# Expert blocks listed in two parts, the first after six of eight batches, and two exponent operands moved from GpSimd to VectorE

## The chip, the cores and the metric

One core of a Trainium2 chip runs the whole kernel. Engines are named as the profile does: PE (TensorE), DVE (VectorE), ACT (ScalarE), POOL (GpSimd), SP (SyncE, which here only starts DMAs). The metric is the device time of one execution in microseconds; the median of several runs counts.

## The reference

x is [8, 512, 256] float32: B = 8 batches of S = 512 tokens with H = 256 features. Two layers are added to x:

```
...
du_dt = zX[:, :, None] * lap_x + zY[:, :, None] * lap_y + zR[:, :, None] * y * (1.0 - y)
...
logits = x @ router_weight
top_vals, top_idx = jax.lax.top_k(logits, K)
scores = jax.nn.softmax(top_vals, axis=-1)
w = jnp.zeros((T, E), x.dtype).at[jnp.arange(T)[:, None], top_idx].set(scores)
gu = jnp.einsum('th,ehf->tef', x, gate_up_proj) + gate_up_proj_bias
...
down = jnp.einsum('tei,eih->teh', act, down_proj) + down_proj_bias
out = jnp.einsum('te,teh->th', w, down)
...
x = x + _L0_ffn_ref(_L0_cond_ref(x, condB_zX[:, None], condB_zY[:, None], condB_zR[:, None], 1, 1), ...)
x = x + _L1_ffn_ref(_L1_cond_ref(x, L1_cond_W1, L1_cond_b1, L1_cond_v, itok_B_0_2), ...)
```

The first layer takes a diffusion step of x (lap_x along the features, lap_y along the tokens), then sends each of the 4096 tokens to the K = 2 of E = 8 experts that its router picks. The second pools x with a masked softmax over the tokens of a batch and passes the result through a product in fp8.

## The kernel before, in words

**Phase A** runs `straight(B, 2, step_a)` on PE, DVE and ACT: one step for each batch. Per batch n, ACT rounds x (`x_hi`), sets `flow` to the reaction term and copies `uT`. PE makes the two differences: `pair` (L824, L825, along the features, banks 2 and 3) and `lap` (L837 to L844, along the tokens, banks 0 and 1); `u_transposed` (L854) and `route` (L863) then make the logits of the batch before, `ranks` (L869 to L871) counts for every token how many before it chose the same expert. DVE multiplies `flow` (L1157), makes the low part of the next x (L1150), adds `pair` (L1166) and `lap` (L1174) into `flow`, which sets `u_ready`, and then does `best_two` of the batch before (L1197 to L1222, top two experts of each token) and, in the first `EARLY` = 4 steps, the `split` of one expert's weights (L1184, L1185). `slots_of` (L1226 to L1230) turns ranks into rows of `regions`, a tensor in HBM with one region of `CAP` rows per expert. In step n DVE does `slots_of(n - 2)` ahead of pair, and `best_two(n - 1)` behind lap. POOL waits for `u_ready` and `slots_set` and scatters each batch with 8 indirect DMAs (L561), two choices by four tiles of 128 tokens. `flow` has FS = 4 buffers; ACT waits for a buffer's scatters before it writes it again.

**Behind the loop** DVE does slots of batch 6, `best_two` of batch 7, one split, slots of batch 7, then the list of the NB = 71 blocks of 128 rows (L1241 to L1259): from the totals of each expert it works out the expert of each block (`block_expert`, `experts_ready`) and its row in `regions` (`block_row`, `addresses_ready`); then the splits of the last three experts and the weights `tok_w` of the two choices. An expert's last block is filled up with a pad.

**SP** stores 8 pads behind the regions' ends (L473), waits for all scatters and pads, loads the rows of blocks 0 to 7 (L484), waits for `rowT_lo_ready`, starts eight loads of constants, and loads the other rows as buffers come free.

**The expert stage** takes the blocks in pairs: PE transposes the rows (L889), ACT rounds them (`rowT_hi`), DVE makes `rowT_lo` (L1274), PE does gate and up with three products of high and low parts (L898), and so on to POOL's scatter of the results (L581). ACT's first `rowT_hi` stands behind a wait for `tok_w` (`odds_step` 2).

**Pooling** begins after DVE has set the low parts of four tables (L1465 to L1471, `lo_set`). POOL then makes `gaps_rhs` for the 8 batches (L594), and PE's `exponents` (L1007) for batch n wait for the n-th of them.

Of the kernel before, what the change touches and what calls it, by code (L numbers as in the profile page):

```python
# [25 lines left out]
ALU = mybir.AluOpType  # L26
# [8 lines left out]
P = 128  # L35
# [44 lines left out]
def adaln_ffn_kernel(nc, x, zx, zy, zr, kinds, router_w, gate_up_w, gate_up_b, down_w, down_b,  # L80
# [26 lines left out]
    CAP = T + P  # L107
    NOWHERE = float(2 * 2 * T)
# [13 lines left out]
    with ExitStack() as ctx:  # L122
# [16 lines left out]
        with ExitStack() as ab:  # L139
# [11 lines left out]
            slot_dst = sb("slot_dst", [P, NB], U32)  # L151
            with ExitStack() as a:
# [28 lines left out]
                slots = sb("slots", [P, B, 2, TB], U32)  # L181
# [3 lines left out]
                pad_row = sb("pad_row", [P, W])  # L185
                pads_at = sb("pads_at", [1, E], I32)
                ends = sb("ends", [P, 5, E])
# [5 lines left out]
                blk_past = uT[:].rearrange("p k s -> p (k s)")[:, 0:NB * E].rearrange("p (n e) -> p n e", e=E)  # L193
                blk_at = sb("blk_at", [P, NB])
# [123 lines left out]
        totals_psum = sem("totals_psum")  # L318
# [95 lines left out]
        total_bank = bank[0][:, 0:E]  # L414
# [6 lines left out]
        EARLY = 4  # L421
# [3 lines left out]
        POOL_TABLES, DECAY_CLEAR = 9, 10  # L425
        score_bank = bank[6][:, 0:R]
# [8 lines left out]
        def _(sp):  # L435
# [35 lines left out]
            for e in range(E):  # L471
                at = sp.value_load(pads_at[0:1, e:e + 1], min_val=0, max_val=E * CAP - P)
                sp.dma_start(regions[ds(at, P), :], pad_row[:]).then_inc(pads_stored, 16)  # L473
# [14 lines left out]
            sp.wait_ge(rowT_lo_ready, 1)  # L488
# [11 lines left out]
            for n in range(UNROLL, NB):  # L500
                load_rows(n)
# [24 lines left out]
        def _(pool):  # L526
# [76 lines left out]
            pool.wait_ge(lo_set, 4)  # L603
            for n in range(B):
                spread_gaps(n)
# [209 lines left out]
        def _(pe):  # L815

            def step_a(n, s, k):
# [9 lines left out]
                if n >= 2:  # L827
                    ranks(n - 2)
# [17 lines left out]
                if n >= 1:  # L846
                    route(n - 1)

# [28 lines left out]
            ranks(B - 2)  # L877
# [3 lines left out]
            pe.matmul(total_bank, ones_b[:], so_far[:, (B - 1) % 2, :, TB], start=True, stop=True).then_inc(totals_psum, 1)  # L881
# [122 lines left out]
            def exponents(n, kind):  # L1004
                pe.wait_ge(spread_ready, n + 1)
# [66 lines left out]
            pe.wait_ge(lo_set, 4)  # L1072
# [37 lines left out]
        def _(dve):  # L1110
# [43 lines left out]
            def step_a(n, s, k):  # L1154
# [8 lines left out]
                dve.wait_ge(flow_step, 2 * n + 1)  # L1163
                for g in range(2):
                    ug = u[:, 2 * g:2 * g + 2, :]
                    op = dve.scalar_tensor_tensor(out=ug, in0=pair[g][:].rearrange("p (t h) -> p t h", h=H),  # L1166
                                                  scalar=zs[:, ZX, ds(n)], in1=ug, op0=ALU.mult, op1=ALU.add)
                    op.then_inc(flow_step if g == 0 else pair_read, 1)
                dve.wait_ge(flow_step, 2 * n + 2)
                dve.wait_ge(pair_read, n + 1)  # L1170
                dve.wait_ge(lap_ready, 2 * n + 2)
                for g in range(2):
                    ug = u[:, 2 * g:2 * g + 2, :]
                    op = dve.scalar_tensor_tensor(out=ug, in0=lap[g][:].rearrange("p (t h) -> p t h", h=H),  # L1174
# [409 lines left out]
```

## Time and profile before

| | us |
|---|---|
| median of 3 runs | 499.33 (498.02 to 505.71) |
| the profiled execution | 502.93 |
| its span | 501.2 |
| phase A to the first gate_up product | 34.2 to 153.1 |
| expert stage | 153.1 to 361.6 |
| picking and adding up | 361.6 to 416.4 |
| pooling and fp8 product | 416.4 to 501.2 |

PE is busy for 370.1 us of the span, DVE 342.7, ACT 212.1 and POOL 169.8. The boundaries of stages are starts of instructions in the trace. 1.7 us lie outside the span. "Remote" in a wait means that the profile found no instruction of this core that released it. A row of the timeline holds start, duration, engine, line, operation, tiles, shape and count; in brackets the idle time ahead of it and its releaser. PEclk is the granted TensorE clock as a share of 2.4 GHz.

### The profile page before, as it was taken

What the parts mean: (1) busy time and instruction counts of PE and PEld (TensorE: products, weight loads), DVE (VectorE), ACT (ScalarE), POOL (GpSimd) and SP (SyncE); (2) the same over time, 40 slices, a digit from 0 to 9 for tenths busy, and PEclk for the clock granted to TensorE, in tenths of its full rate; (3) what the DMA queues carried; (4) which work ended last, traced back from release to release, by engine and by line L of the source; (5) the groups of instructions that cost most, each with busy time, mean ns of one, the idle gap of its engine ahead of it and who ended that gap; (6) DMA issues with size and microseconds to landing.
All of it is one profiled execution on the core that took longest, in us unless ns stands there. A gap on an engine that the chain in (4) does not pass through costs nothing.

```text
span 501.2 us, 8309 instructions
## 1 busy us (share of the span) xinstructions
PE 370.1 (74%) x2221; PEld 308.0 (61%) x2221; DVE 342.7 (68%) x838; ACT 212.1 (42%) x364; POOL 169.8 (34%) x188
## 2 busy tenths in 40 slices
PE   1987848262008999998889999999619876798862
PEld 1876637162006888887778788888514444787761
DVE  6799456350924888877777787877569944677883
ACT  4740524010002444433334344443326545599972
POOL 4027737465540234333333333433420007011221
PEclk9978659565556999999999999999958996799995
DMA  6969212122324332333222223311089800014536
GB/s 213 364 223 337 108 46 111 67 90 90 112 92 102 107 110 89 99 93 103 84 88 96 89 77 99 105 60 44 35 316 352 297 2 0 1 22 64 83 46 124
DMA packets 41325, 58.13 MB, mean 116 GB/s; under 512 B 6462, under 2 KB 30914, under 8 KB 41154
## 3 DMA queue, kind: packets, MB, share of 16 engines
q1 hardware_dynamic: 31106, 36.62, 23.1%
q0 software_dynamic: 10176, 20.98, 13.9%
q8 instruction: 21, 0.34, 0.3%
q14 instruction: 22, 0.18, 0.1%
HBM read 31.15 MB, written 27.34 MB: 117 GB/s over the span
## 4 chain that ended last, share of the span: by engine, by line
PE 33%; DVE 20%; issue 18%; another core or an unknown queue 7%; ACT 7%; POOL 5%; DVEq 3%; DMA 3%; SPq 0%; POOLq 0%; ACTq 0%
PE gu_banks L898 13%; PE bank L898 7%; POOL regions L561 4%; DVE gu_sum L1286 3%; DVEq L1284 2%; PE bank L926 2%; PE bank L889 2%; DVE lift L1507 2%; DMA regions<-flow,slots 2%; DVE act L1303 2%; DVE actT_lo L1309 2%; ACT rowT_hi L662 2%; PE bank L935 1%; ACT scaled L760 1%
## 5 line engine op out<-in xcount | busy, mean ns | idle before, releaser
L581 POOL DMA_INDIRECT y_rows<-outs,slot_dst x71 | 70.0, 986 | 145.6 <-ACT outs L680 130.9
L561 POOL DMA_INDIRECT regions<-flow,slots x64 | 69.0, 1079 | 67.3 <-DVE slots L1230 49.3
L898 PE MATMUL gu_banks<-gu_hi,rowT_hi 128*128 x142 | 60.2, 424 | 1.6 <-DVE rowT_lo L1274 1.6
L898 PE MATMUL gu_banks<-gu_lo,rowT_hi 128*128 x142 | 56.8, 400 | 0.0
L898 PE MATMUL gu_banks<-gu_hi,rowT_lo 128*128 x142 | 56.8, 400 | 0.0
L1286 DVE TENSOR_TENSOR gu_sum<-gu_banks,gu_bias 128x512 f32<-128x512 f32 x71 | 48.3, 687 | 10.7 <-issue 1.1
L1274 DVE TENSOR_TENSOR rowT_lo<-bank,rowT_hi 128x512 fp32r<-128x512 f32 (+1 forms) x37 | 24.8, 670 | 42.4 <-ACT rowT_hi L662 42.4
L667 ACT ACTIVATE gelu<-gate 128x512 f32<-128x512 f32 (+1 forms) x37 | 22.8, 616 | 51.4 <-DVE gate L1294 46.9
L898 PE MATMUL bank<-dn_hi,actT_hi 128*128 x142 | 40.2, 283 | 0.0
L898 PE MATMUL bank<-dn_lo,actT_hi 128*128 x142 | 40.1, 282 | 0.0
L898 PE MATMUL bank<-dn_hi,actT_lo 128*128 x142 | 39.8, 280 | 0.0
L672 ACT ACTIVATE actT_hi<-bank 128x512 fp32r<-128x512 f32 (+1 forms) x37 | 21.5, 582 | 42.5 <-PE bank L926 42.5
L889 PE MATMUL bank<-ident,rows 128*128 128x128 f32 x142 | 22.4, 280 | 22.8 <-DMA rows<-regions 22.8
L889 PEld LDWEIGHTS bank<-ident,rows 128*128 128x128 f32 x142 | 18.4, 145 | 28.0 <-issue 23.1
L680 ACT ACTIVATE outs<-bank 128x512 f32<-128x512 f32 (+1 forms) x37 | 21.5, 582 | 26.1 <-PE bank L898 25.5
L1411 DVE SCALAR_TENSOR_TENSOR X<-picks,tok_w,X 128x256 f32<-128x256 f32 x64 | 27.3, 478 | 5.9 <-DMA picks<-y_rows 5.3
L898 PEld LDWEIGHTS gu_banks<-gu_lo,rowT_hi 128*128 128x128 f32 x142 | 27.2, 192 | 6.4
L898 PEld LDWEIGHTS gu_banks<-gu_hi,rowT_hi 128*128 128x128 f32 x142 | 27.4, 193 | 5.3 <-issue 2.0
L662 ACT ACTIVATE rowT_hi<-bank 128x512 fp32r<-128x512 f32 (+1 forms) x37 | 20.9, 564 | 21.3 <-PE bank L889 21.3
L935 PE MATMUL bank<-dn_bias,ones 128*128 x71 | 23.3, 328 | 8.7 <-issue 5.0
L1309 DVE TENSOR_TENSOR actT_lo<-bank,actT_hi 128x512 fp32r<-128x512 f32 (+1 forms) x37 | 24.7, 667 | 7.3 <-issue 3.8
L898 PEld LDWEIGHTS gu_banks<-gu_hi,rowT_lo 128*128 128x128 f32 x142 | 27.4, 193 | 3.3
(295 smaller groups left out, 975.1 us busy)
## 6 DMA issues: line engine op xcount, KB each, us to landing
rows<-regions SPq DMA_DIRECT2D x71, 136.0 KB
picks<-y_rows SPq DMA_DIRECT2D x16, 512.0 KB, 7.2
X<-in_x SPq DMA_DIRECT2D x8, 512.0 KB, 8.2
gu_lo<-in_L_ffn_gate_up_proj SPq DMA_DIRECT2D x8, 512.0 KB, 8.3
out<-X SPq DMA_DIRECT2D x7, 512.0 KB, 6.5
out<-ffn_sum POOLq DMA_DIRECT2D x7, 512.0 KB, 5.6
dn_lo<-in_L_ffn_down_proj SPq DMA_DIRECT2D x8, 256.0 KB, 8.5
gu_bias<-_L_ffn_gate_up_proj_bias SPq DMA_DIRECT2D x1, 2048.0 KB
```

Source lines behind the costliest of these rows:

```text
L561: pool.indirect_dma_start(out=regions, out_offset=bass.IndirectOffsetOnAxis(ap=slots[:, n, c, t:t + 1], axis=0), in_=flow[:, n % FS, t, :] ...
L581: pool.indirect_dma_start(out=y_rows, out_offset=bass.IndirectOffsetOnAxis(ap=slot_dst[:, m:m + 1], axis=0), in_=outs[:, m % UNROLL, :], i ...
L662: a.activation(rowT_hi[:, g % 2, 0:cols], bank[4][:, 0:cols], ACT.Copy).then_inc(rowT_hi_ready, 1)
L667: a.activation(gelu[:, 0:cols], gate[:, 0:cols], ACT.Gelu_apprx_sigmoid).then_inc(gelu_ready, 1)
L672: a.activation(actT_hi[:, 0:cols], bank[5][:, 0:cols], ACT.Copy).then_inc(actT_hi_ready, 1)
L889: mm = pe.transpose(bank[4][:, (i * KH + half) * P:(i * KH + half + 1) * P], rows[:, n % UNROLL, half * P:(half + 1) * P], ident[:])
L898: mm = pe.matmul(acc, left[:, cols], right[:, ds(expert), part, :].rearrange("p e f -> p (e f)"), start=(not begun and part == 0 and left ...
L935: pe.matmul(acc, ones2[:], dn_bias[:, ds(expert), :].rearrange("r e h -> r (e h)"), start=True, stop=False)
L1274: dve.tensor_tensor(rowT_lo[:, g % 2, 0:cols], bank[4][:, 0:cols], rowT_hi[:, g % 2, 0:cols].bitcast(F32), ALU.subtract).then_inc(rowT_lo_ ...
L1286: dve.tensor_tensor(gu_sum[:, :, i * I:(i + 1) * I].unsqueeze(1), gu_banks[:, 2 * (g % 2) + i].rearrange("p (o i two) -> p o two i", o=1, ...
L1309: dve.tensor_tensor(actT_lo[:, 0:cols], bank[5][:, 0:cols], actT_hi[:, 0:cols].bitcast(F32), ALU.subtract).then_inc(actT_lo_ready, 1)
L1411: op = dve.scalar_tensor_tensor(out=X[:, n * TB + t, 0:H], in0=picks[:, s, t, c, :], scalar=tok_w[:, c, n * TB + t:n * TB + t + 1], in1=X[ ...
```

## The change

1. DVE's step n now does flow, x_low of the next batch, `split(n - 1)`, `best_two(n - 1)`, then adds pair in one instruction over both banks, does `slots_of(n - 1)`, and adds lap in one instruction. `best_two` and `slots_of` stand ahead of `u_ready(n)`, and slots come one step earlier. PE's `ranks(n - 1)` stands behind `route(n - 1)`.
2. The list of blocks is made in two parts. `first_blocks`, after step CUT = 6, uses the totals of six batches: FIRST_NB = (2 · 6 · 512 − 8 · 127) // 128 = 40 blocks that are full by then. `late_blocks`, behind the slots of batch 7, lists the other 31. `ranks` makes the totals at n = 5 and n = 7.
3. SP loads the rows of blocks 0 to 7 once the scatters of six batches, the first pad and both laps of batch 7 are done; then come the 8 pads, rows 8 to 15, the wait for all scatters, the constants, rows 16 to 39, and behind the pads and the late list rows 40 to 70.
4. `slots`, `pad_row` and `pads_at` live longer, `blk_past` has its own tile, and a tile that nothing uses keeps `flow` clear of the next phase's tiles.
5. In the pooling, DVE makes `gaps_rhs` of the first two batches behind its four low parts; POOL makes the other six after that.

```diff
+    CUT = B - 2
+    FIRST_NB = (2 * CUT * S - E * (P - 1)) // P
...
             sp.wait_ge(addresses_ready, 1)
-            for e in range(E):
...
-            sp.wait_ge(addresses_ready, 2)
-            for s in range(FS):
-                sp.wait_ge(scattered[s], 16 * 2 * TB * (B // FS))
-            sp.wait_ge(pads_stored, 16 * (E + 1))
+            for n in range(CUT):
+                if n + FS >= CUT:
+                    sp.wait_ge(scattered[n % FS], 16 * 2 * TB * (n // FS + 1))
+            sp.wait_ge(pads_stored, 16)
+            sp.wait_ge(lap_ready, 2 * B)
...
             for n in range(UNROLL):
                 load_rows(n)
-            sp.wait_ge(rowT_lo_ready, 1)
+            sp.wait_ge(addresses_ready, 2)
+            for e in range(E):
+                at = sp.value_load(pads_at[0:1, e:e + 1], min_val=0, max_val=E * CAP - P)
+                sp.dma_start(regions[ds(at, P), :], pad_row[:]).then_inc(pads_stored, 16)
+            for n in range(UNROLL, 2 * UNROLL):
+                load_rows(n)
+            for s in range(FS):
+                sp.wait_ge(scattered[s], 16 * 2 * TB * (B // FS))
...
-            for n in range(UNROLL, NB):
+            for n in range(2 * UNROLL, FIRST_NB):
+                load_rows(n)
+            sp.wait_ge(pads_stored, 16 * (E + 1))
+            sp.wait_ge(addresses_ready, 3)
+            for n in range(FIRST_NB, NB):
                 load_rows(n)
...
-            pool.wait_ge(lo_set, 4)
-            for n in range(B):
+            pool.wait_ge(lo_set, LO_PARTS + OWN_GAPS)
+            for n in range(OWN_GAPS, B):
                 spread_gaps(n)
...
-                if n >= 2:
-                    ranks(n - 2)
                 if n >= 1:
                     u_transposed(n - 1)
...
                 if n >= 1:
                     route(n - 1)
+                    ranks(n - 1)
...
                 pe.wait_ge(so_far_ready, n + 1)
+                if n == CUT - 1 or n == B - 1:
+                    pe.matmul(total_bank[n % 2], ones_b[:], so_far[:, n % 2, :, TB], start=True, stop=True)
...
                 if n + 1 < B:
                     x_low(n + 1)
-                if n >= 2:
-                    slots_of(n - 2)
+                if n >= 1:
+                    split(n - 1)
+                    best_two(n - 1)
                 dve.wait_ge(pair_psum, 2 * n + 2)
...
+                if n >= 1:
+                    slots_of(n - 1)
                 dve.wait_ge(pair_read, n + 1)
                 dve.wait_ge(lap_ready, 2 * n + 2)
...
-                if n >= 1:
-                    best_two(n - 1)
-                if n < EARLY:
-                    split(n)
+                if n == CUT:
+                    first_blocks()
...
+            def first_blocks():
+                dve.memset(ends_of(ONE), 1.0)
+                dve.wait_ge(ranks_psum, CUT)
...
+                blocks_from(0, FIRST_NB)
+                dve.tensor_copy(block_row[:, 0:FIRST_NB], blk_at[0:1]).then_inc(addresses_ready, 1)
...
+            def late_blocks():
+                dve.wait_ge(ranks_psum, B)
...
+                blocks_from(FIRST_NB, LATE_NB)
...
             straight(B, 2, step_a)
-            slots_of(B - 2)
+            split(B - 1)
             best_two(B - 1)
-            split(EARLY)
             slots_of(B - 1)
...
+            late_blocks()
...
+            for n in range(OWN_GAPS):
+                dve.tensor_tensor(gaps_rhs[:, n], max_rhs[:].bitcast(F32).unsqueeze(1).broadcast_to([P, TB, P]),
...
```

On DVE, in the middle of phase A, the kernel before has slots, then pair (L1166), lap (L1174), then the copy that opens `best_two`:

```order
L1226 TENSOR_TENSOR placed<-pick,bank 128x64
L1229 TENSOR_REDUCE slots_f<-placed 128x8
L1230 CAST slots<-slots_f 128x8
L1166 SCALAR_TENSOR_TENSOR flow<-gu_banks,zs,flow 128x2x256 x2
L1174 SCALAR_TENSOR_TENSOR flow<-gu_banks,zs,flow 128x2x256 x2
L1197 COPY logits<-bank 128x32
L1200 MAX best<-logits 128x8 x4
```

The changed kernel at the same place, from the end of `best_two` over pair (L1180) and lap (L1186) to the next `best_two`:

```order
L1231 COPY chosen_by<-so_far 128x8
L1180 SCALAR_TENSOR_TENSOR flow<-gu_banks,zs,flow 128x4x256
L1235 TENSOR_TENSOR placed<-pick,bank 128x64
L1238 TENSOR_REDUCE slots_f<-placed 128x8
L1239 CAST slots<-slots_f 128x8
L1186 SCALAR_TENSOR_TENSOR flow<-gu_banks,zs,flow 128x4x256
L1172 TENSOR_TENSOR flow<-flow,X 128x4x256
L1165 TENSOR_TENSOR x_lo<-X,x_hi 128x4x256
L1166 TENSOR_TENSOR x_lo<-X,x_hi 128x4x2
L1193 TENSOR_TENSOR gu_lo<-gu_lo,gu_hi 128x1024
L1194 TENSOR_TENSOR dn_lo<-dn_lo,dn_hi 128x512
L1206 COPY logits<-bank 128x32
```

The copy of the logits has moved from directly behind lap to behind the flow product, x_low and the split of the next step; slots stand between pair and lap, of the batch whose `best_two` ran just ahead.

On PE, in the same loop, the kernel before has the ranks of an older batch between the last pair product and the transposes:

```order
L825 MATMUL gu_banks<-x_lo,diff 128x512
L869 MATMUL bank<-chosen_by,above 128x32
L870 MATMUL bank<-so_far,ones_b 128x32
L871 MATMUL bank<-base_b,ones_b 128x32
L854 MATMUL bank<-ident,flow 128x128 x8
L837 MATMUL gu_banks<-x_hi,diff 128x512
```

The changed kernel has them behind lap (L853, L855) and route (L875), ahead of the next pair (L837):

```order
L853 MATMUL gu_banks<-x_lo,diff 128x256 x2
L855 MATMUL gu_banks<-x_lo,diff 128x512
L875 MATMUL bank<-router_sb,uT 128x8 x8
L883 MATMUL bank<-chosen_by,above 128x32
L884 MATMUL bank<-so_far,ones_b 128x32
L885 MATMUL bank<-base_b,ones_b 128x32
L837 MATMUL gu_banks<-x_hi,diff 128x512
```

PE now waits for DVE's `so_far` after the route, before it begins the next pair.

## Rows read from the trace of the kernel before

**Rows 1.** Busy time by stage: start:end, length, then per engine (see header)

```profile
core 0: us, PE busy (x) PEld busy (x) DVE busy (x) ACT busy (x) POOL busy (x), PEclk, DMA share, GB/s
34.20:153.10 118.90, 54.36 (x304) 46.76 (x303) 63.18 (x231) 24.41 (x40) 69.01 (x64) 0.64 0.33 116
153.10:361.60 208.50, 197.48 (x1205) 168.91 (x1205) 156.61 (x357) 83.84 (x148) 71.21 (x80) 0.99 0.28 87
```

**Rows 2.** The same, from one u_ready to the next; three steps between left out

```profile
36.05:46.24 10.19, 8.04 (x56) 6.98 (x55) 9.65 (x33) 1.62 (x4) 8.06 (x8) 1.00 0.93 311
...
93.26:106.72 13.46, 7.31 (x43) 6.98 (x43) 6.79 (x28) 1.19 (x2) 4.71 (x5) 0.59 0.14 53
```

**Rows 3.** Waits of DVE, 34.2 to 153.1: total us, times, longest

```profile
DVE logits L1197 <- remote: 24.6, 3, 14.0
DVE flow L1174 <- remote: 10.5, 2, 7.8
```

**Rows 4.** Timeline of DVE in phase A

```profile
17.53 1.41 DVE L1174 SCALAR_TENSOR_TENSOR flow<-gu_banks,zs,flow 128x512 f32<-128x512 f32 x2 [1.61 <-PE gu_banks L844]
...
38.65 1.22 DVE L1184 TENSOR_TENSOR gu_lo<-gu_lo,gu_hi 128x1024 fp32r<-128x1024 f32 x1
...
42.74 0.21 DVE L1226 TENSOR_TENSOR placed<-pick,bank 128x64 f32<-128x64 f32 x1
...
48.84 1.22 DVE L1184 TENSOR_TENSOR gu_lo<-gu_lo,gu_hi 128x1024 fp32r<-128x1024 f32 x1
...
91.85 1.41 DVE L1174 SCALAR_TENSOR_TENSOR flow<-gu_banks,zs,flow 128x512 f32<-128x512 f32 x2 [7.82 <-remote]
...
124.63 0.19 DVE L1197 COPY logits<-bank 128x32 f32<-128x32 f32 x1 [14.04 <-remote]
...
129.35 0.17 DVE L1230 CAST slots<-slots_f 128x8 uint32<-128x8 f32 x1
...
134.70 1.20 DVE L1184 TENSOR_TENSOR gu_lo<-gu_lo,gu_hi 128x1024 fp32r<-128x1024 f32 x1
```

**Rows 5.** Timeline of POOL in phase A

```profile
49.09 1.80 POOL L561 DMA_INDIRECT regions<-flow,slots  x1 [0.31 <-issue]
...
73.92 0.96 POOL L561 DMA_INDIRECT regions<-flow,slots  x1 [7.22 <-DVE slots L1230]
...
102.06 0.96 POOL L561 DMA_INDIRECT regions<-flow,slots  x1 [7.64 <-DVE slots L1230]
...
121.06 0.96 POOL L561 DMA_INDIRECT regions<-flow,slots  x1 [0.30 <-issue]
...
135.82 5.02 POOL L561 DMA_INDIRECT regions<-flow,slots  x1 [0.30 <-issue]
```

**Rows 6.** Timeline of PE in phase A and at the start of the experts

```profile
48.88 1.95 PE L854 MATMUL bank<-ident,flow 128*128 128x128 f32 x8
...
53.90 0.39 PE L844 MATMUL gu_banks<-x_lo,diff 128*128 128x512 f32 x1
55.56 2.63 PE L863 MATMUL bank<-router_sb,uT 128*128 128x8 f32 x16 [1.28 <-ACT uT L646]
...
75.02 1.85 PE L863 MATMUL bank<-router_sb,uT 128*128 128x8 f32 x16
...
79.73 1.07 PE L854 MATMUL bank<-ident,flow 128*128 128x128 f32 x8
...
82.79 0.39 PE L844 MATMUL gu_banks<-x_lo,diff 128*128 128x512 f32 x1
...
150.37 1.09 PE L889 MATMUL bank<-ident,rows 128*128 128x128 f32 x4 [22.83 <-DMA rows<-regions]
153.09 0.79 PE L898 MATMUL gu_banks<-gu_hi,rowT_hi 128*128 x1 [1.63 <-DVE rowT_lo L1274]
```

**Rows 7.** Timeline of SP's queue: the pads

```profile
130.78 8.65 SPq L473 DMA_DIRECT2D regions<-pad_row  x8
```

**Rows 8.** Timeline of POOL and DVE at the start of the pooling

```profile
416.46 8.93 POOL L594 TENSOR_TENSOR gaps_rhs<-max_rhs,spread 128x512 fp32r<-128x512 f32 x8 [48.88 <-DVE decay_lhs L1471]
...
426.03 0.69 DVE L1478 TENSOR_TENSOR probs_lo<-probs,probs_hi 128x512 fp32r<-128x512 f32 x1
```

More of the change, by code:

```diff
@@ L151, in adaln_ffn_kernel @@
             slot_dst = sb("slot_dst", [P, NB], U32)
+            slots = sb("slots", [P, B, 2, TB], U32)
+            pad_row = sb("pad_row", [P, W])
+            pads_at = sb("pads_at", [1, E], I32)
             with ExitStack() as a:
@@ L413, in adaln_ffn_kernel @@
         rank_bank = [bank[6 + s][:, 2 * TB * E:3 * TB * E].rearrange("p (e t) -> p e t", t=TB) for s in range(2)]
-        total_bank = bank[0][:, 0:E]
+        total_bank = [bank[6 + s][:, 3 * TB * E:3 * TB * E + E] for s in range(2)]
         W_DMAS, BIAS_DMAS, PLACE_DMAS = 2, 1, 2
@@ L876, in _ @@
             straight(B, 2, step_a)
-            ranks(B - 2)
             u_transposed(B - 1)
@@ L1230, in slots_of, with rounded_down @@
                 dve.tensor_copy(slots[:, n], slots_f[:]).then_inc(slots_set, 1)
+            COUNT, PADDED, END, ONE, JUMP, FULL, TAKEN, AT, ROOM, BIG = range(10)
+            ends_of = lambda i: ends[:, i, :]
+            def rounded_down(plus, into):
+                then(dve.tensor_scalar(ends_i[:, 0, :], ends_of(COUNT), float(plus), None, ALU.add))
+                then(dve.tensor_scalar(ends_i[:, 1, :], ends_i[:, 0, :], 7, 7, ALU.logical_shift_right,
+                                       ALU.logical_shift_left))
+                then(dve.tensor_copy(ends_of(into), ends_i[:, 1, :]))
@@ new lines, in blocks_from @@
+            def blocks_from(first, count):
+                own = slice(first, first + count)
+                then(dve.tensor_tensor_scan(ends_of(END), ends_of(ONE), ends_of(PADDED), 0.0, ALU.mult, ALU.add))
+                then(dve.tensor_tensor(blk_past[:, 0:count], blk_f[:, 0:count].unsqueeze(2).broadcast_to([P, count, E]),
+                                       ends_of(END).unsqueeze(1).broadcast_to([P, count, E]), ALU.is_ge))
+                then(dve.tensor_reduce(blk_at[:, 0:count], blk_past[:, 0:count], AX.X, ALU.add))
+                then(dve.tensor_scalar(block_is[:, own], blk_at[:, 0:count], float(E - 1), None, ALU.min))
+                dve.tensor_copy(block_expert[:, own], block_is[0:1, own]).then_inc(experts_ready, 1)
+                then(dve.tensor_tensor(blk_past[:, 0:count], blk_past[:, 0:count],
+                                       ends_of(JUMP).unsqueeze(1).broadcast_to([P, count, E]), ALU.mult))
+                then(dve.tensor_reduce(blk_at[:, 0:count], blk_past[:, 0:count], AX.X, ALU.add))
+                then(dve.tensor_tensor(blk_at[:, 0:count], blk_at[:, 0:count], blk_f[:, 0:count], ALU.add))
@@ L1232, in _ @@
             x_low(0)
             straight(B, 2, step_a)
-            slots_of(B - 2)
+            split(B - 1)
             best_two(B - 1)
-            split(EARLY)
             slots_of(B - 1)
-            COUNT, PADDED, END, ONE, JUMP = range(5)
-            ends_of = lambda i: ends[:, i, :]
-            dve.memset(ends_of(ONE), 1.0)
-            dve.wait_ge(totals_psum, 1)
-            then(dve.tensor_copy(ends_of(COUNT), total_bank))
-            dve.tensor_tensor(pads_at[:], ends[0:1, COUNT], base_f[0:1], ALU.add).then_inc(addresses_ready, 1)
@@ L1245, in _ @@
-            then(dve.tensor_scalar(ends_i[:, 0, :], ends_of(COUNT), float(P - 1), None, ALU.add))
-            then(dve.tensor_scalar(ends_i[:, 1, :], ends_i[:, 0, :], 7, 7, ALU.logical_shift_right,
-                                   ALU.logical_shift_left))
-            then(dve.tensor_copy(ends_of(PADDED), ends_i[:, 1, :]))
-            dve.tensor_scalar(ends_of(JUMP), ends_of(PADDED), -1.0, float(CAP), ALU.mult, ALU.add)
-            then(dve.tensor_tensor_scan(ends_of(END), ends_of(ONE), ends_of(PADDED), 0.0, ALU.mult, ALU.add))
@@ L1257, in _ @@
-            then(dve.tensor_reduce(blk_at[:], blk_past, AX.X, ALU.add))
-            then(dve.tensor_tensor(blk_at[:], blk_at[:], blk_f[:], ALU.add))
-            dve.tensor_scalar(block_row[:], blk_at[0:1], float(E * CAP), None, ALU.min).then_inc(addresses_ready, 1)
             dve.wait_ge(top_ready, B)
             dve.tensor_tensor(odds[:, 0], top[:, :, 1], top[:, :, 0], ALU.subtract).then_inc(odds_step, 1)
-            for e in range(EARLY + 1, E):
-                split(e)
+            late_blocks()
```

67 lines of the change are left out of this document (36 added, 31 removed).

## The prediction

> **What bounds the kernel now.** I read the table of busy time by stage first, to see where there is slack: from 34.2 to 153.1 us DVE is busy 63.18 of 118.90 us, POOL 69.01 and PE 54.36 at a granted clock of 0.64, so nothing is busy for more than 58% of it; this stage is bound by hand-overs [rows 1]. Two of its steps, from one u_ready to the next, frame it: 10.19 us, of which DVE works 9.65, and 13.46, of which it works 6.79. Together the rows say that the five steps from 36.05 to 106.72 took 14.1 us each [rows 2]. The waits of DVE name what is lost: logits 24.6 us in 3 waits and the flow of L1174 10.5 in 2, all "remote" (the profile cannot name the sender), 35.1 us [rows 3].
>
> What do these waits have in common? POOL. Its stream of scatters that began at 73.92 was 10.1 us old when DVE began to wait at 84.03 (91.85 less 7.82); the one of 102.06 was 8.5 us old when the wait of 14.04 us before 124.63 began, at 110.59. That wait ended 2.6 us after the stream's last scatter (121.06 and 0.96) [rows 4, 5]. So I read: while POOL issues scatters back to back for some 8 us or more, PE's completion counts reach DVE late, and they come when POOL pauses. A batch of 8 scatters takes 10.1 us (15 of them in 19.0 us, 1.27 each).
>
> The stage ends serially: u_ready(7) at 106.72, logits(7) at 124.63, slots(7) at 129.35, the block list and odds to 134.70, POOL's last batch after that, rows at PE at 150.37 after an idle time of 22.83 that a DMA ended, first gate_up product at 153.09 [rows 2, 4 to 6]. That is 46.4 us from u_ready(7). The expert stage after it is bound by PE, and its work is the same before and after.
>
> **The change part by part.** *The step of phase A.* DVE has the same operations per batch, so 10.2 us of work, that of the step without waits [rows 2] (two STT of two banks become one each; I give no gain for it). New is that best_two(n-1) stands inside step n, behind flow, x_low and split, and that pair, slots and lap follow it. From split to slots_of DVE needed 4.1 us (38.65 to 42.74) [rows 4], so it asks for the logits 4.1 us after the last u_ready. PE gives them after transposes and lap of 3.45 us (79.73 to 83.18) and a route of 1.85 at the full 2.4 GHz, with 0.3 for hand-overs 5.6; near 1.2 GHz after 5.41 (48.88 to 54.29) and 2.63, about 8.2 [rows 6]. The wait is 1.5 to 4.1 us and the period 11.7 to 14.3. I take 13: granted clocks of 1.00 and 0.59 in the two steps leave it between the ends [rows 2].
>
> On this lie late counts. The streams are now one batch long, 10.1 us, and a step of 13 leaves POOL a pause of 3. Late waits began 8.5 and 10.1 us into a stream, so the last 0 to 2.3 us of a stream (up to 10.8 us long, next paragraph) can hold a count; I take the middle, 1.1. The period is 14.1. Slots of batch n-1 are now set in step n, not n+1, so POOL starts a step earlier and ends a step earlier.
>
> *POOL beside DVE.* DVE's run flow, x_low, split now opens every step beside scatters. The row that stands out is the scatter of 5.02 us at 135.82, beside the splits that DVE began at 134.70; against the usual 0.96 it lost 4.06. Beside the split from 48.84 on one took 1.80, a loss of 0.84 [rows 4, 5]. The Trainium skill, SBUF — State Buffer, section "Who interferes with whom", says that a DVE instruction with two SBUF inputs contends with a GpSimd instruction that reads SBUF. The first of these rows agrees, the second much less. By that rule at its worst every step would hold POOL for the 4.1 us of the run, a batch would take 14.2 us and POOL would not pause, which is rival C. From the rows alone: 0 to 4.06 per batch, nearest the 0.84 of a single split; I take 0.7, a batch of 10.8, and POOL still pauses.
>
> *Start and end of phase A.* u_ready(0) comes at 18.95 (17.53 and 1.41) [rows 4]; no scatter runs yet, so step 1 takes 11.7 and u_ready(1) comes at 30.65. Six steps of 14.1 bring u_ready(7) to 115.25, against 106.72 before: phase A's loop itself gets later by 8.5 us, since best_two is now within it from the start.
>
> The tail pays that back. After u_ready(7): logits at +5.6 (clean), best_two 2.8, ranks and slots to +9, the late list of 31 blocks 5 (the list of 71 and the odds took 5.2, 129.52 to 134.70 [rows 4]; smaller tiles, more small operations), odds and weights 0.9, on which ACT's first rowT_hi waits, then rowT_hi and rowT_lo to the first gate_up product: +16.2. The six-batch list (some 4.4 us of DVE after step 6) is covered: step 7 has no x_low (1.2) and waits for logits anyway; without that cover it would cost 3. If the count of the logits or ranks is held to the end of batch 6's stream and 2.6 beyond, it is +22.7. I take 18.4, nearer the clean end, since the stream is one batch long. For the first expert steps, which run beside batch 7's scatters, I add 2 us (0 to 10). The start is then worth 115.25 + 18.4 + 2 = 135.65, against 153.09: **17.4 us gained**. Rows 0 to 7 wait for six batches and lap_ready 16, and land before u_ready(7)+9; not the limit. SP's pads, 8.65 us for 8 [rows 7], now stand ahead of rows 8 to 15, but these are wanted four pairs later (some 5.8 us a pair, 208.5 us over 36 pairs [rows 1]), so 23 us after the start: hidden. The eight constant loads move with them into the same cover. Rows 40 to 70 wait for pads and for all scatters, 20 pairs later.
>
> *Pooling.* POOL made 8 gaps in 8.93, 1.12 each; a DVE subtraction of the same size took 0.69 [rows 8]. PE's first exponents come 0.4 us earlier. POOL's six start 1.4 us later, when DVE's two are made, but the first of them, the third batch's, is then ready at 416.46 + 1.4 + 1.1, about 419.0, ahead of the 419.8 that three of 1.12 give now: nothing becomes later. Bounds 0 to 1; I take **0.4**.
>
> **Sum.** 17.4 + 0.4 = 17.8. The profiled execution took 502.93 us (span 501.2 and 1.7 around it), so the changed one would take 485.1. It lies 3.6 above the median of 499.33, so the forecast for the median is 499.33 − 17.8 = **481.5 us**. With periods of 13 to 15.5 it is 475 to 490.
>
> **Rivals.**
> *B, no late counts.* With pauses in every step, counts are never held, and PE keeps the full clock. Period 11.7: u_ready(7) at 18.95 + 7 × 11.7 = 100.85, start at 117.05, gain 36.0 + 0.4: 462.9. For it: no remote wait began in the first 8 us of a stream. Against: a clock of 0.64 over the stage [rows 1].
> *C, the slower side: POOL's stream fills the step.* A batch's stream starts about 1.3 us before u_ready; if the logits' count is held to its end (9.5 us after u_ready) and 2.6 beyond, DVE starts best_two at +12.1 and still has 6.2 us of best_two, pair, slots and lap to go: period 18.3. Then u_ready(7) is at 140.45, the tail 22.7, with the 2 us the start is at 165.15: 12.1 − 0.4 later, 511.0. Without the 2 and with quicker release it fades; it becomes slower than before from a period of 16.9. For it: each long remote wait ended only with the stream. Against: those streams were two batches long.
> *D, gain eaten at the start of the expert stage.* Logits or ranks held in the tail, then batch 7's stream of 10.1 us holds the first experts' counts to u_ready(7)+28.4: start worth 143.65, gain 9.4 + 0.4, 489.5.
>
> **Chances.** A (481.5) 0.60, B 0.18, C 0.12, D 0.10. About 2%, 10 us, is what a measurement of this kernel tells from no change. A gives 0.52 faster and 0.08 within; B 0.18 faster; C 0.07 within and 0.05 slower; D 0.06 faster and 0.04 within. Together 0.76, 0.19, 0.05. The range 462 to 498 leaves out C and the far side of B.
>
> **What would show it.** Right: u_ready steps of 13 to 15.5 us with DVE's remote waits together under 12 us; POOL's streams one batch long with pauses of 2 to 4 us; first gate_up product near 134, 16 to 20 us after u_ready(7), rowT_hi's releaser odds or DVE, not DMA; in the pooling, DVE's gaps at about 0.7 us each and PE's first exponents behind the first of them. Wrong: POOL without pauses (C), remote waits gone and steps of 11.7 (B), or PE idle for DVE in the first four pairs (D). If PE's expert stage were longer than 208.5 us by over 5 us, the step "its work is the same" would have failed.

## The result, and the profile after

The changed kernel takes 481.14 us (median of 10 runs, 479.4 to 481.7) against 498.99 (10 runs, 494.01 to 505.71) for the kernel before: the ratio is 0.9668, with a 95% interval of 0.9633 to 0.9702. It is faster. (Ratios here are formed over undisturbed runs alone, so they can differ from the quotient of two medians, and the profiled execution of before is a disturbed one.) The profiled executions lie further apart, 479.62 against 502.93: the one of before was 3.9 us above its median, that of the changed kernel 1.5 below.

Busy time by stage and by step, changed kernel (columns as in [rows 1]; the cuts are u_ready(1), the first gate_up product and the last scatter of results; below that, single steps from u_ready to u_ready):

```profile
core 0: us, PE busy (x) PEld busy (x) DVE busy (x) ACT busy (x) POOL busy (x), PEclk, DMA share, GB/s
29.95:131.65 101.70, 60.12 (x337) 52.30 (x336) 70.18 (x247) 26.68 (x44) 63.99 (x62) 0.70 0.40 138
131.65:339.80 208.15, 196.95 (x1205) 167.85 (x1205) 155.97 (x356) 83.74 (x148) 73.17 (x83) 0.99 0.29 90
...
42.72:56.80 14.08, 9.14 (x52) 7.93 (x52) 9.50 (x32) 4.94 (x8) 8.30 (x9) 0.74 0.58 230
...
83.43:96.63 13.20, 9.33 (x53) 8.12 (x53) 9.45 (x33) 3.77 (x6) 8.30 (x9) 0.76 0.24 86
96.63:113.36 16.73, 7.86 (x48) 6.91 (x47) 12.54 (x49) 1.14 (x2) 8.13 (x9) 0.70 0.28 92
```

The first gate_up product comes at 131.65 instead of 153.09 [rows 6], 21.4 us earlier. The expert stage has its old length, 208.15 against 208.50 [rows 1], and what follows is 1.5 shorter (138.1 against 139.6). So the gain was made ahead of the experts, as forecast. Its 21.4 us hold some of the length of the run of before: a kernel that differs from it only by two short stops of POOL (e7 below) had its first gate_up product at 149.19, 17.5 us after that of the changed kernel. Steps 2 to 6 take 13.3 us on average (66.68 us from 29.95 to 96.63); the seventh, the one with the first list in it, 16.73.

Waits of DVE from 18 to 160 us, changed kernel:

```profile
DVE logits L1206 <- PE bank L875: 18.1, 6, 4.1
...
DVE logits L1206 <- issue: 4.7, 1, 4.7
DVE logits L1206 <- remote: 3.2, 1, 3.2
```

Against [rows 3] the remote waits are 3.2 us instead of 35.1. What DVE waits for now is PE's own work, about 3.3 us a step (the 4.1 are of step 3, where DVE had the logits at 50.98, 1.0 us after PE's route ended). Timeline of DVE around the one remote wait and in the tail:

```profile
96.56 0.15 DVE L1266 COPY ends<-bank 128x8 f32<-128x8 f32 x1
...
101.41 1.23 DVE L1172 TENSOR_TENSOR flow<-flow,X 128x1024 f32<-128x1024 f32 x1
...
107.60 0.19 DVE L1206 COPY logits<-bank 128x32 f32<-128x32 f32 x1 [3.21 <-remote]
...
112.08 1.28 DVE L1186 SCALAR_TENSOR_TENSOR flow<-gu_banks,zs,flow 128x1024 f32<-128x1024 f32 x1
...
119.76 0.19 DVE L1206 COPY logits<-bank 128x32 f32<-128x32 f32 x1 [4.66 <-issue]
...
123.44 0.17 DVE L1239 CAST slots<-slots_f 128x8 uint32<-128x8 f32 x1
...
129.82 0.19 DVE L1301 TENSOR_TENSOR tok_w<-odds,tok_w 128x32 f32<-128x32 f32 x1
130.81 0.69 DVE L1307 TENSOR_TENSOR rowT_lo<-bank,rowT_hi 128x512 fp32r<-128x512 f32 x1 [0.79 <-issue]
```

u_ready(7) is at 113.36 (112.08 and 1.28), and 18.3 us later PE begins the experts. POOL's streams, changed kernel, one of an ordinary step and the one of the step with the list:

```profile
69.54 0.96 POOL L574 DMA_INDIRECT regions<-flow,slots  x1 [2.71 <-DVE slots L1239]
70.81 1.11 POOL L574 DMA_INDIRECT regions<-flow,slots  x1 [0.30 <-issue]
72.22 0.96 POOL L574 DMA_INDIRECT regions<-flow,slots  x1 [0.30 <-issue]
73.49 1.43 POOL L574 DMA_INDIRECT regions<-flow,slots  x1 [0.30 <-issue]
...
96.22 0.95 POOL L574 DMA_INDIRECT regions<-flow,slots  x1 [2.77 <-DVE slots L1239]
97.48 0.96 POOL L574 DMA_INDIRECT regions<-flow,slots  x1 [0.30 <-issue]
...
103.80 1.43 POOL L574 DMA_INDIRECT regions<-flow,slots  x1 [0.30 <-issue]
105.53 0.96 POOL L574 DMA_INDIRECT regions<-flow,slots  x1 [0.30 <-issue]
```

Streams are one batch long with pauses of about 3 us. In the ordinary step DVE's flow, x_low and split run beside the first scatters, and two of these take 1.11 and 1.43 us; in the step with the list the first six take 0.95 or 0.96 and only the seventh, beside the split's second subtraction, 1.43. And the logits there were late, as PE's timeline shows:

```profile
102.38 1.85 PE L875 MATMUL bank<-router_sb,uT 128*128 128x8 f32 x16
...
131.65 0.79 PE L910 MATMUL gu_banks<-gu_hi,rowT_hi 128*128 x1 [6.15 <-DVE rowT_lo L1307]
```

The route ended at 104.23, 8.0 us into the stream, and DVE got it at 107.60, 1.1 us after the stream's end. In the pooling DVE makes its two gaps in 0.65 us each:

```profile
394.20 1.29 DVE L1507 TENSOR_TENSOR gaps_rhs<-max_rhs,spread 128x512 fp32r<-128x512 f32 x2
...
395.07 0.79 PE L1022 MATMUL gu_banks<-gaps_rhs,score_lhs 128*128 128x512 f32 x1 [4.08 <-DVE gaps_rhs L1507]
```

### The profile page after: what moved, and what is told of

Same layout as the page of the kernel before. It is cut to its first block, busy times and chain, and to the rows that moved or that the text cites. A ratio compares the mean times of both kernels' runs of the same rounds, so it can differ in the third digit from the quotient of the medians.

```text
span 477.9 us, 8320 instructions
## 1 busy us (share of the span) xinstructions
PE 368.6 (77%) x2222; PEld 307.0 (64%) x2222; DVE 344.3 (72%) x845; ACT 211.5 (44%) x364; POOL 164.7 (34%) x186
## 4 chain that ended last, share of the span: by engine, by line
PE 49%; DVE 29%; issue 8%; ACT 7%; DVEq 3%; DMA 2%; another core or an unknown queue 1%; SPq 0%; POOLq 0%; ACTq 0%
PE gu_banks L910 14%; PE bank L910 8%; DVE X L1444 6%; PE bank L875 3%; PE gu_banks L837 3%; DVE gu_sum L1319 3%; PE bank L938 3%; PE gu_banks L838 2%; DVEq L1317 2%; PE bank L901 2%; DVE flow L1180 2%; PE bank L947 2%; PE bank L866 2%; DVE lift L1545 2%; DVE actT_lo L1342 2%
## 5 line engine op out<-in xcount | busy, mean ns | idle before, releaser
L574 POOL DMA_INDIRECT regions<-flow,slots x64 | 66.2, 1035 | 59.8 <-DVE slots L1239 41.6
L659 ACT ACTIVATE uT<-bank 128x512 f32<-128x512 f32 x16 | 8.8, 594 | 63.0 <-PE bank L866 49.2
L614 POOL DMA_DIRECT2D out<-ffn_sum x7 | 10.0, 1431 | 56.3 <-DVE ffn_sum L1554 50.3
L910 PEld LDWEIGHTS bank<-dn_hi,actT_hi 128*128 128x128 f32 x142 | 26.7, 188 | 0.1
```

The source lines that it names most:

```text
L574: pool.indirect_dma_start(out=regions, out_offset=bass.IndirectOffsetOnAxis(ap=slots[:, n, c, t:t + 1], axis=0), in_=flow[:, n % FS, t, :] ...
L910: mm = pe.matmul(acc, left[:, cols], right[:, ds(expert), part, :].rearrange("p e f -> p (e f)"), start=(not begun and part == 0 and left ...
```

## The experiments

**The two halves apart.** The first kernel has the new order of the loop on DVE and PE alone, with one list and SP's old waits:

```diff
 # from the kernel before, DVE step n
-                if n >= 2:
-                    slots_of(n - 2)
+                if n >= 1:
+                    split(n - 1)
+                    best_two(n - 1)
...
+                if n >= 1:
+                    slots_of(n - 1)
...
-                if n >= 1:
-                    best_two(n - 1)
-                if n < EARLY:
-                    split(n)
 # and PE: ranks(n - 1) behind route(n - 1)
```

> The kernel before with the new order of the loop alone (split and best_two of batch n-1 ahead of pair, slots between pair and lap, ranks behind route, so POOL's streams are one batch long); one list of 71 blocks at the end, SP waits for all scatters and pads. Theory: both halves of the change pay. Steps of 12.8 to 14 us as in the changed kernel, u_ready(7) at 110 to 114, slots(7) near 123, but rows wait for batch 7's stream (10.1 us) and its landing, so the first gate_up product is at 143 to 146 and the time 492 to 496, ratio 0.985 to 0.995. Rival 1, the whole gain is the order: the first gate_up product is near 132 to 135 and the time 481 to 484. Rival 2, the whole gain is the list in two parts: no gain here, 497 to 501.

Measured: 494.17 us, a ratio of 0.9829 (0.974 to 0.9917) to the kernel before beside it: the theory's time, and a ratio just below its 0.985 to 0.995. Rival 1, the whole gain from the order, fell. Its PE timeline:

```profile
138.36 1.09 PE L887 MATMUL bank<-ident,rows 128*128 128x128 f32 x4 [17.35 <-DMA rows<-regions]
141.08 0.79 PE L896 MATMUL gu_banks<-gu_hi,rowT_hi 128*128 x1 [1.63 <-DVE rowT_lo L1268]
```

The first gate_up product is 12.0 us earlier than in the profile of before, 2 us earlier than the theory's 143 to 146; no remote wait is left at all. PE then stands for 17.35 us for rows that wait for batch 7's scatters. The second kernel has the two lists and SP's new order with the old loop (`first_totals` copies the totals of six batches, the rest of the list stays in `first_blocks`):

```diff
 # from the changed kernel, DVE step n
-                if n >= 1:
-                    split(n - 1)
-                    best_two(n - 1)
+                if n == CUT + 1:
+                    first_totals()
+                if n >= 2:
+                    slots_of(n - 2)
...
+                if n >= 1:
+                    best_two(n - 1)
+                if n < 4:
+                    split(n)
...
+            slots_of(B - 2)
+            first_blocks()
             best_two(B - 1)
```

> The changed kernel with the loop order of before (slots of n-2 ahead of pair, best_two of n-1 behind lap, splits in the first four steps and at the end); the two lists and SP's new order stay, the first list is made behind slots(6), where DVE waits for the logits of batch 7. Theory: DVE's remote waits come back as in the kernel before (some 25 to 35 us), slots(7) near 129, late list and three splits to 140, first gate_up product at 141 to 144 against 153 before; time 487 to 491, ratio 0.975 to 0.985. Rival 1, the whole gain is the order: 497 to 501. Rival 2, the whole gain is the lists: 481 to 484.

Measured: 497.6 us, ratio 0.9927 (0.9895 to 0.9959). The theory had 0.975 to 0.985: a miss, and the time is the 497 to 501 of rival 1. Its waits of DVE and its timelines of SP and PE say why:

```profile
DVE logits L1209 <- remote: 18.7, 2, 10.1
DVE flow L1187 <- remote: 18.3, 3, 12.3
```

```profile
127.10 17.30 SPq L486 DMA_DIRECT2D rows<-regions  x8
```

```profile
148.08 1.09 PE L903 MATMUL bank<-ident,rows 128*128 128x128 f32 x4 [17.54 <-issue]
150.80 0.79 PE L912 MATMUL gu_banks<-gu_hi,rowT_hi 128*128 x1 [1.63 <-DVE rowT_lo L1316]
```

The remote waits are back at 37 us. One of them, 12.3 us ahead of lap, holds up the first list, which comes behind that step, so SP begins to load only at 127.10; and then its eight loads, issued beside POOL's stream of batches 6 and 7, take 17.30 us where those of the kernel of the new order, issued after the stream, took 8.08. The early list is there, and the long stream takes its use away. By first gate_up products the order alone is worth 12.0 us, the lists alone 2.3 and both 21.4, against the long profile of before; measured from the kernel of both, the lists add 9.4 to the order, the order 19.2 to the lists. By the ratios the halves are worth 1.7% and 0.7% and both 3.3%, so that some 4 us exist only together, by the profiles 7; the interval of the order alone is as wide as that difference.

**Loading early, and where the list stands.** Two kernels and the changed one again, on one chip. In the first SP waits for all eight batches:

```diff
             sp.wait_ge(lap_ready, 2 * B)
+            for s in range(FS):
+                sp.wait_ge(scattered[s], 16 * 2 * TB * (B // FS))
```

> The changed kernel, but SP waits for the scatters of all eight batches before it loads the first rows. Theory: the last scatter ends at 134.3, SP begins some 2.4 us later, rows reach PE 3.4 us after that, the first gate_up product comes at 142 to 144, time 490 to 494: this is the part of the gain that loading ahead of the last two batches brings. Rival, the rows could come late without harm since the weights of the choices hold ACT until 130: first gate_up product before 136, time under 486.

In the second the list, without the copy of its totals, stands just ahead of the late one:

```diff
                 if n == CUT:
-                    first_blocks()
+                    first_totals()
...
+            first_blocks()
             late_blocks()
```

> The changed kernel, but the first list is made behind the slots of batch 7, just ahead of the late one; only the copy of the six batches' totals stays where it was. Theory: in its place in the loop the first list is covered by a wait for the logits that a late count ends anyway, so u_ready(7) stays at 112 to 113.5, and at the end its 4.7 us stand on the path, with rows loaded only behind it (some 5 us more): first gate_up product at 136 to 142, time 485 to 491. Rival, the list costs its 4.9 us in the loop too: u_ready(7) at 108 to 110 and the first gate_up product at 131 to 136, time 480 to 485.

> The changed kernel itself, beside the others on one chip, for the direct differences: 479 to 482, first gate_up product at 131 to 132.

Measured: 492.72 us (ratio 0.9769, 0.9689 to 0.9849) with SP waiting, 483.78 (0.9584, 0.9519 to 0.9649) with the list at the end, and 483.37 (0.9569, 0.9499 to 0.9639) for the changed kernel, which is above its expected 479 to 482. Loading ahead of the last two batches is worth some 9 us here; without it PE waited 17.42 us for rows:

```profile
142.94 1.09 PE L903 MATMUL bank<-ident,rows 128*128 128x128 f32 x4 [17.42 <-DMA rows<-regions]
```

But the place of the list makes no difference to the time, and the theory that the loop hides it fell: with the list at the end u_ready(7) came at 111.72, with the list in the loop, on the same chip, at 116.42, and only there was a remote wait (3.3 us). Of these 4.7 us the step with the list accounts for 3.8 (16.86 against 13.04); 0.9 had come up before it, in steps in which both kernels do the same. At the end the list costs 3.2 (21.9 against 18.7 from u_ready(7) to the first gate_up product). By the profiles the experts even began 1.5 us earlier with the list at the end (133.62 against 135.09), and lost that again later; where was not followed further.

**Is it POOL's stream?** In the changed kernel POOL began an even batch only with the slots of the odd one behind it, so streams were 16 scatters long:

```diff
-                pool.wait_ge(slots_set, n + 1)
+                pool.wait_ge(slots_set, 2 * (n // 2) + 2)
```

> The changed kernel, but POOL begins an even batch only when the slots of the odd batch behind it are set: streams of 16 scatters, 20 us, with longer pauses; all else as it is. Theory (PE's counts come late when a stream is over some 8 us old): remote waits of DVE of 3 to 10 us come back in two or three of the steps, 8 to 20 us in all, first gate_up product at 138 to 150, time 487 to 500. Rival, the counts of before were late for another reason (PE's own clock, the traffic of loads) and the grouping of the scatters is no cause: remote waits stay at 0 to 4 us, the time within 480 to 484.

And POOL stopped in the middle of batches 0 to 5:

```diff
                 for t in range(TB):
+                    if t == 2 and n + 2 < B:
+                        pool.wait_ge(lap_ready, 2 * (n + 3))
                     for c in range(2):
```

> The changed kernel, but POOL stops in the middle of each batch 0 to 5 until both laps of the running step are done, so no stream inside the loop has more than 4 to 5 scatters on end (some 5 to 6 us). Theory: the remote wait of 3.2 us for the logits in the step behind the first list goes, u_ready(7) comes at 110 instead of 113.4, and the time falls by 2 to 4 us to 477 to 479. Rival, that wait is the first list's own cost (4.9 us of DVE in that step): u_ready(7) stays at 113, time 480 to 482. Rival 2, POOL's stops push slots and flow buffers late: time 483 to 490.

Measured, beside the two halves above: 499.96 us (ratio 0.996, 0.9917 to 1.0004) with long streams, 476.1 (0.9455, 0.9366 to 0.9543) with broken ones. Long streams bring the remote waits back, 12.0 us on the logits in two waits, and the first gate_up product to 140.61; then PE stands once more in the first pairs, beside the stream of 134.48 to 154.7:

```profile
140.61 0.79 PE L910 MATMUL gu_banks<-gu_hi,rowT_hi 128*128 x1 [5.05 <-DVE rowT_lo L1307]
...
159.78 1.12 PE L938 MATMUL bank<-ident,act 128*128 128x128 f32 x4 [10.40 <-DVE act L1336]
```

That is the loss of rival D, which put 8 us more there than the forecast, in a kernel in which POOL's stream is twice as long. With broken streams no remote wait is left, u_ready(7) comes at 110.03 and the first product at 128.71. So the 3.2 us in the changed kernel were POOL's doing: this kernel changes nothing on DVE. The changed kernel did not run beside it, so the gain over that is not measured.

The same was tried on the kernel before, in two ways. The first waited in the middle of a batch for a count:

```diff
                 for t in range(TB):
+                    if t == 2 and n + 2 < B:
+                        pool.wait_ge(u_ready, n + 3)
```

> The kernel before with one wait more: POOL stops in the middle of each batch n of 0 to 5 until u_ready of batch n+2, so that a stream has some 8 scatters on end instead of 16 to 25. Theory (the age of the stream makes PE's counts late): DVE's remote waits fall from 35 us to under 12, u_ready(7) comes at 100 or earlier, the wait of 14 us ahead of the logits of batch 7 shrinks below 5, and the time falls by 8 to 20 us to a ratio of 0.96 to 0.985. Rival, the pauses only delay the scatters: same remote waits or later slots, ratio 0.995 to 1.02.

Measured: 499.67 us, ratio 0.9972 (0.9913 to 1.0032), remote waits still 29.2 us. That is a miss, but POOL's timeline shows that it is no test of the theory: within its batches POOL stopped for 4.06 us once and for 0.47 once, and else ran on, since it was so far behind that the count was mostly there. A pause that can't be met early settles it:

```diff
                     if t == 2:
+                        wait_count(pool, paused, n)
+                        pool.memset(pause[:], 0.0).then_inc(paused, 1)
+                        pool.wait_ge(paused, n + 1)
```

> The kernel before with a pause of POOL in the middle of each batch that cannot be met early: a memset of an unused tile and a wait for it, some 2 us behind every fourth scatter; it adds about 16 us to POOL's work and changes nothing of the output. (The stop tried before it waited on a count that was there already, so POOL went on without a stop.) Theory: broken streams let PE's counts through; DVE's remote waits fall from 30 to 35 us to under 12, u_ready(7) comes at 90 to 100, ratio 0.96 to 0.985. Rival, a pause of 2 us is too short or the scatters' rate is no cause: remote waits stay over 20 us, POOL's work is longer, ratio 1.0 to 1.02.

Measured: 492.39 us, a ratio of 0.9955 (0.9919 to 0.9991) to the kernel before beside it. The ratio lies between the theory's and the rival's; by cause the theory holds: DVE's remote waits are gone.

```profile
DVE logits L1203 <- PE bank L869: 7.9, 3, 5.5
...
DVE flow L1180 <- remote: 0.2, 1, 0.2
```

One pause of 1.6 us in every eight scatters is enough for that: remote waits of 0.2 us instead of 35.1. The time gains little because POOL, with 13 us of memsets more, is now the engine that is late: slots(7) are set at 107.71 (129.35 before, [rows 4]), but its last scatter is at 133.74, and PE waits for rows till 140.40.

**What makes a stream hurt.** Age was my reading: counts late from some 8 us on. The steps of the changed kernel speak against it, since there the route ends 7 to 8 us into every stream and DVE has a remote wait in one only. What sets that one apart are the durations of the scatters. So the instructions of that step were put in another order, flow and split ahead of the list:

```diff
                     split(n - 1)
+                    if n == CUT + 1:
+                        first_blocks()
                     best_two(n - 1)
...
-                if n == CUT:
-                    first_blocks()
```

> The changed kernel, but in the step of batch 7 DVE does flow and split(6) ahead of the first list, not behind it; the instructions are the same. In the steps without the list DVE's flow, x_low and split run beside POOL's first scatters, which then take 1.1 and 1.4 us, and the logits come on time; in the step with the list they take 0.96 each and the logits were 3.2 to 4.2 us late. New theory (a stream that nothing disturbs makes PE's counts late, its age is not what counts): with flow and split first the scatters are held up as in the other steps, the remote wait falls under 1 us, u_ready(7) comes 2 to 4 us earlier and the time falls by 2 to 4 us against the changed kernel in the same comparison. Rival, the age of the stream (route ends 7 to 8 us into it) or the list's own DVE time: nothing moves, within 1 us of the changed kernel.

> The changed kernel itself beside the two above: 479 to 485, a remote wait of 3 to 4 us in the step with the first list.

Measured: 475.88 us (474.75 to 476.81; ratio 0.9607, 0.957 to 0.9644) against 479.88 for the changed kernel (478.31 to 480.7; 0.9685, 0.9645 to 0.9724). No run of the one reaches the other: 4.0 us. POOL, PE and DVE in that step, with flow and split first:

```profile
97.00 0.96 POOL L574 DMA_INDIRECT regions<-flow,slots  x1 [2.97 <-DVE slots L1239]
98.26 1.11 POOL L574 DMA_INDIRECT regions<-flow,slots  x1 [0.30 <-issue]
99.68 1.44 POOL L574 DMA_INDIRECT regions<-flow,slots  x1 [0.30 <-issue]
```

```profile
103.20 1.85 PE L875 MATMUL bank<-router_sb,uT 128*128 128x8 f32 x16
...
128.31 0.79 PE L910 MATMUL gu_banks<-gu_hi,rowT_hi 128*128 x1 [5.33 <-issue]
```

```profile
105.15 0.19 DVE L1206 COPY logits<-bank 128x32 f32<-128x32 f32 x1
```

The stream begins at 97.00 and the route ends at 105.05, again 8.0 us into it, and DVE reads the logits 0.1 us later, without a wait. So the age of a stream does not decide, nor does the list's own time. What differs ahead of the route's end is that two of the first three scatters were held up by 0.15 and 0.48 us, where in the changed kernel only the seventh was, 0.4 us ahead of that end. Nor is it the number of scatters: in the kernel in which SP waits (e6) seven were begun when the routes of three ordinary steps ended, and DVE had those logits within 0.5 us. That the hold-up itself lets the count through is argued from this; it was not tried without moving DVE's work. The list is now covered: the step takes 13.49 us, like the others. The time is some 4% below that of the kernel before beside it.

**The pooling alone**, on the same chip:

```diff
-        LO_PARTS, OWN_GAPS = 4, 2
+        LO_PARTS, OWN_GAPS = 4, 0
```

> The changed kernel with the pooling's part undone: POOL makes all eight gaps. Theory: PE's first exponents come 0.4 us later behind the last low part, the rest follows: 0.2 to 0.6 us slower than the changed kernel in the same comparison, hardly to be told. Rival, DVE's two pieces delay its next work: 0 to 0.5 us faster.

Measured: 481.0 us (479.96 to 484.25; 0.9722, 0.9674 to 0.977) against 479.88. That is the expected side and more than the expected size, but the two sets of runs overlap, so the size is open. The profiles show 0.3 at the first exponents, which PE begins 1.18 us after the last low part with POOL's gaps and 0.90 with DVE's, and 0.7 at DVE's first `states` (6.14 against 5.46 after that part): with POOL's gaps DVE's `probs_lo` and `falls` ahead of it take 1.03 and 1.36 us instead of 0.70 and 0.97.

## Why the prediction was right, and where not

**The bound and the mechanism** held. The hand-overs of phase A were the cost, the remote waits came from POOL's long streams (e3, e4 and e12 show it from both sides), one-batch streams removed nearly all of them, and the gain arose before the experts. The 35.1 us of remote waits were not all late counts, though. Of the longest, 14.04 us up to 124.63, PE's route was itself unfinished until 119.76, since its input was late (last section), and the two ages of 8.5 and 10.1 us are those at which DVE began to wait, not those at which PE's work ended. Loading rows ahead of the last two batches is the other half, some 9 us.

**The number** came out at 481.5 against 481.14, and that it is so close is luck. Against the changed kernel's own profile the sum was 485.1, and that took 479.62. The offset of 3.6 from the profiled run of before to its median was carried over to a kernel whose profiled run lies below its median, and this made up for a start of the experts that was put 4.0 us too late and a rest that was put 1.5 too long. The terms:

| term | forecast | measured |
|---|---|---|
| u_ready(0) | 18.95 | 18.37 |
| step 1 | 11.7 | 11.58 |
| steps 2 to 6, each | 14.1 (13 + 1.1 late) | 13.3, with 1.0 late in one and 0.3 in another |
| step 7 | 14.1 | 16.73, 3.2 of it late |
| u_ready(7) | 115.25 | 113.36 |
| from there to the first gate_up product | 18.4 | 18.3 |
| loss in the first expert steps | 2 | none |
| first gate_up product, with that loss | 135.65 | 131.65 |
| pooling | 0.4 gained | 0.3 to the first exponents |

**The late counts** were put at 1.1 in six steps, 2.2 in the tail and 2 in the first pairs, 10.8 us in all. In the tail and in the first pairs there were none. In the loop the lag from the end of PE's route to DVE's copy comes to 4.8 us in all, 3.4 of it in step 7, where 6.6 were put, evenly spread. It differs from one execution to the next: with the same loop it is 3.5 us in e10 and e11 and 7.4 in e8, with 0.4 to 1.2 in four steps and 4.2 in step 7, where the route had ended at 106.45. There u_ready(7) came at 116.42, near the forecast's 115.25, and PE's first gate_up product near its 135.65:

```profile
110.67 0.19 DVE L1206 COPY logits<-bank 128x32 f32<-128x32 f32 x1 [3.34 <-remote]
```

```profile
135.09 0.79 PE L910 MATMUL gu_banks<-gu_hi,rowT_hi 128*128 x1 [6.59 <-issue]
```

The step "the last 0 to 2.3 us of a stream can hold a count" rested on the age of a stream, and e9 shows that age does not decide. The clean waits were sized well: PE gave the logits 3.3 us after DVE asked (1.5 to 4.1 forecast), at a granted clock of 0.74 to 0.77, between its two levels. Two slips in the working change nothing here: the slow end of that wait comes to 8.3 and 4.2 us from its rows, not 8.2 and 4.1, and rival C's turning point of 16.9 us comes to 16.4 with C's own tail and loss.

**"The six-batch list is covered"** failed for the place that it has. Its 4.9 us moved flow and split behind the first scatters, the first six ran undisturbed, and the count was late: the step grew by about 3.5 us, near the 3 that the prediction gave for lost cover, but by another way. e9 shows that the cover is there when flow and split stand first.

**The tail** came out at 18.3, but not as put: no count was late there, and the clean terms were longer than 16.2 (logits at +6.4, slots at +10.1, list and odds 6.4). PE's route took 3.56 us there, at the lower level of its clock (0.50 granted from 113.36 to 119.76), where 1.85 at the upper one was put in.

**POOL beside DVE.** The excess was put at 0.7 us a batch; the ordinary streams show 0.62 (1.11 and 1.43 against 0.96). The Trainium skill, SBUF — State Buffer, section "Who interferes with whom", says that a DVE instruction with two SBUF inputs contends with a GpSimd instruction that reads SBUF. The trace agrees in part: the scatters beside the end of flow and x_low (70.81) and beside the second subtraction of the split (73.49 and 103.80) are held up, others beside flow and the first subtraction take 0.96 (101.27 and 102.53). At its worst it would have cost 4.1 a batch, and no batch of the changed kernel showed that. It was weighed as a cost only; by e9 the hold-up seems to have been of use.

**The rivals.** B, no late counts: e1, e4 and e9 have almost none in the loop, and still take 12.8 to 14.1 us a step, since PE's clock falls in every step. The eight pair products of the changed kernel take 3.55 us (0.63 each, 0.50 granted from 68.3 to 71.9), behind waits of 2.97 and 1.23 us; in the kernel before, at 1.00 granted, they took 2.1 (0.39 each, 76.7 to 78.8). These 1.5 us are most of what lies between 13.3 and B's 11.7. C, a stream that fills the step, did not happen. D's loss appeared only where the streams were doubled (e3).

## What to carry to other kernels

Ask of a wait that the profile calls remote what another engine streams at that time, and look at that engine's pauses before the waiting one's work. Halves of a change should be tried apart and together: the early list was worth 2 to 4 us without the short streams and about 9 with them. Small work that is put first in a step can cost what it would not cost later in the step: the list cost some 3.5 us ahead of flow and split, and nothing to be seen behind them.

## What was not expected of the hardware

While POOL issued indirect DMAs back to back at 0.96 us each with gaps of 0.3, PE's completion counts reached DVE more than 3 us late after six such scatters in a row, and in the kernel before up to 10 us late: DVE had the count of a lap that ended at 83.18 at 91.85, and that of a route that ended at 86.56 at 96.77. ACT was hit too. In the kernel before, PE's transposes, ACT's second copy of their result and PE's route read:

```profile
109.65 1.94 PE L854 MATMUL bank<-ident,flow 128*128 128x128 f32 x8
```

```profile
115.46 0.60 ACT L646 ACTIVATE uT<-bank 128x512 f32<-128x512 f32 x1 [2.89 <-remote]
```

```profile
116.20 3.56 PE L863 MATMUL bank<-router_sb,uT 128*128 128x8 f32 x16 [4.61 <-issue]
```

The transposes ended at 111.59, ACT had the second count 3.9 us later, so the route ended only at 119.76, and its count came 4.9 us late in turn. That is DVE's wait of 14.04 us.

A pause of 1 to 2 us in the stream removed DVE's remote waits (e4, e12), and with a hold-up of two scatters by 0.6 us together the counts came on time in e9 and at most 1.2 us late in e8. One scatter of 1.48 us at 80.26 did not help the lap of 83.18. So pauses in POOL's stream let the counts through, and hold-ups seem to; by what path on the chip the scatters hold them, and how many in a row it takes, stays open. SP's issue of loads was slowed as well: eight took 8.08 us after a stream (e1), 17.30 beside one (e2) and 11.51 partly beside one (e5). But the eight pads of e1, issued beside a stream too, took 8.49, so that a stream does not slow every issue.
